# Gate tiles of chunk 0 behind the small projection, weight transfers on GpSimd's queue, and another order model

**Profile.** One profiled execution on the slowest core, in us unless ns is written; L12 is line 12 of the kernel. 1 busy time (PEld: TensorE's weight loads), 2 busy tenths in 40 slices (PEclk: granted clock), 3 DMA queues, 4 the chain that ended last, 5 costly groups with the idle time before them and its releaser, 6 DMA issues.

```text
span 3222.4 us, 53746 instructions; the slowest of 8 cores (3196.0 to 3222.4 us)
## 1 busy us (share of the span) xinstructions
PE 2065.4 (64%) x18464; PEld 1412.8 (44%) x18464; DVE 2146.1 (67%) x1818; ACT 1790.8 (56%) x3003; POOL 298.8 (9%) x564
## 2 busy tenths in 40 slices
PE   1443544444443658985868975868876868759768
PEld 0232222233332445652455642555644555536657
DVE  2005997545456979998997898887989887940020
ACT  1115885345245757876847676848678658621222
POOL 1110000000000011110101100111100101101111
PEclk9666666677776779997989986989987989969889
DMA  7766665868893687784787775686765676615655
GB/s 130 167 154 153 169 171 146 192 179 224 203 241 101 202 257 216 239 247 135 212 245 216 220 205 148 194 255 198 217 193 159 171 220 185 189 55 186 201 177 190
DMA packets 355980, 609.05 MB, mean 189 GB/s; under 512 B 42218, under 2 KB 216746, under 8 KB 355714
## 3 DMA queue, kind: packets, MB, share of 16 engines
q1 hardware_dynamic: 275860, 330.20, 36.9%
q0 software_dynamic: 79856, 275.42, 30.2%
HBM read 462.13 MB, written 80.97 MB: 169 GB/s over the span
## 4 chain that ended last, share of the span: by engine, by line
PE 24%; DMA 24%; issue 14%; DVE 14%; SPq 13%; ACT 10%; DVEq 0%; ACTq 0%; POOLq 0%
PE PB L1370 11%; DMA d_xin<-xh 7%; DVE U L778 5%; PE PB L1417 5%; SPq L390 4%; SPq L473 3%; ACT dA L1097 3%; DVE U L794 3%; DMA DXR<-DX 3%; DMA fw<-d_win 2%; DMA wp_sb<-wp 2%; PE FB L1266 2%; DMA fxn<-d_xs 1%; DMA out<-XR 1%; ACT L1194 1%
## 5 line engine op out<-in xcount | busy, mean ns | idle before, releaser
L778 DVE TENSOR_TENSOR_SCAN U<-dA,U 128x3088 bf16<-128x3088 f32 (+1 forms) x192 | 1127.8, 5874 | 59.5 <-ACT dA L1097 59.5
L1097 ACT ACTIVATE dA<-DXR,Aq 128x384 f32<-128x384 f32 (+1 forms) x1536 | 760.5, 569 | 267.9 <-DVE U L778 137.7
L1370 PE MATMUL PB<-wp_sb,hT 128*128 128x256 bf16 x5120 | 618.1, 281 | 154.6 <-DMA hT<-d_yg 96.8
L1370 PEld LDWEIGHTS PB<-wp_sb,hT 128*128 128x128 bf16 x5120 | 513.7, 101 | 237.8 <-issue 164.8
L1417 PE MATMUL PB<-xnP,wp_sb 128*128 128x384 bf16 (+1 forms) x3072 | 528.3, 319 | 44.0 <-ACT hT L1194 43.5
L1266 PE MATMUL FB<-fxn,fw 128*128 128x384 bf16 (+1 forms) x1536 | 347.8, 388 | 234.0 <-DMA fw<-d_win 135.4
L1417 PEld LDWEIGHTS PB<-xnP,wp_sb 128*128 128x128 bf16 x3072 | 307.5, 101 | 215.5 <-issue 72.8
L762 DVE TENSOR_TENSOR U<-DXR,bcB_sb 128x3072 bf16<-128x3072 bf16 (+1 forms) x192 | 301.8, 1575 | 147.5 <-DMA DXR<-DX 122.1
L631 POOL DMA_DIRECT2D wp_sb<-d_wp x392 | 206.9, 528 | 1792.8 <-PE PB L1417 1032.9
L1266 PEld LDWEIGHTS FB<-fxn,fw 128*128 128x128 bf16 x1536 | 170.9, 118 | 381.2 <-issue 328.7
L794 DVE TENSOR_TENSOR U<-U,bcC_sb 128x3072 bf16<-128x3072 bf16 (+1 forms) x192 | 302.2, 1574 | 0.3
(11 more groups left out here) (115 smaller groups left out, 1923.5 us busy)
## 6 DMA issues: line engine op xcount, KB each, us to landing
wp_sb<-d_wp POOLq DMA_DIRECT2D x392, 512.0 KB, 4.9
DXR<-DX SPq DMA_DIRECT2D x256, 288.0 KB, 5.8
fw<-d_win SPq DMA_DIRECT2D x160, 256.0 KB, 4.9
wp_sb<-d_qv POOLq DMA_DIRECT2D x60, 512.0 KB, 5.0
x<-d_xin SPq DMA_DIRECT2D x256, 99.0 KB, 3.1
DXR<-DX SPq DMA_DIRECT2D x128, 192.0 KB, 4.3
wp_sb<-wp POOLq DMA_DIRECT2D x40, 512.0 KB, 12.6
d_wp<-wp_sb SPq DMA_DIRECT2D x40, 512.0 KB, 11.0
```

The costliest lines, as they stand in the source:

```text
L778: ve.tensor_tensor_scan(out=u, data0=dA[:, p % 2, 0:8 * (T + 2)], data1=u, initial=0.0, op0=ALU.mult, op1=ALU.add).then_inc(*at("scan", p))
L1097: a = ac.activation(out=seg(dA, p % 2, T)[:, 4 * h + j, 2:T + 2], in_=DXR[:, p % 3, h, 0:T], func=AF.Exp, scale=Aq[:, col:col + 1])
L1370: m = te.matmul(out=PB[:, b, q2 * 256:(q2 + 1) * 256], lhsT=lhs(pc * 8 + kk, j), rhs=w[:, kk * 256:(kk + 1) * 256], start=(pc == 0 and kk ...
```

**Old kernel.**

| what | value |
|---|---|
| time, three runs | 3225.43, 3236.39 (median), 3237.60 us |
| the profiled execution | 3223.93 us, span of the slowest core 3222.4 us |
| spans of the eight cores | 3196.0 to 3222.4 us |
| TensorE busy (matmul) | 2065.4 us, 64% |
| VectorE busy | 2146.1 us, 67% |
| ScalarE busy | 1790.8 us, 56% |
| first and last scan start | 275.9 and 2824.7 us |
| VectorE by 40 slices, busy tenths | 2005997545456979998997898887989887940020 |
| TensorE by 40 slices, busy tenths | 1443544444443658985868975868876868759768 |
| DMA by 40 slices, busy tenths | 7766665868893687784787775686765676615655 |

**Reference program.**

```python
x = x + mamba(layernorm(x))      # 8 batches, 2048 tokens, width 1024
x = x + ffn(layernorm(x))        # width 4096, exact gelu, plus a rank-4 update
                                 # built from tokens 1..16
x = x + block_attention(layernorm(x))   # 16 heads, blocks of 64 tokens
x = x + ffn(layernorm(x))

def mamba(x):
    xn = layernorm(x) * gamma + beta
    xin, z = split(xn @ W_in.T + b_in)          # 2 x 2048 channels
    xc = silu(conv15(xin) + conv_b)             # depthwise, causal
    dt_low, B, C = split(xc @ W_x.T)            # 64, 16, 16: the small projection
    delta = softplus(dt_low @ W_dt.T + b_dt)
    h[t] = h[t-1] * exp(delta[t] * A) + delta[t] * B[t] * xc[t]   # 16 states
    y = sum_n(h * C) + xc * D
    return x + (y * silu(z)) @ W_out.T + b_out
```

**Change tried.** Chunk 0's F computes all 16 x tiles and convolutions first, then the small projection, then the 16 z tiles; later chunks keep their order. In chunk 0 the convolved half and the gate half of a tile are stored and loaded by separate transfers, and the small projection reads both halves of its input into hT, with no wait between them; the first loads of chunk 0's P into hT wait for it. The stores of cast weights and the loads of fw and cw move from SyncE's queue to GpSimd's; a store stands two casts behind its cast. The planner models transfers as sharing one pipe, with a length for each kind, adds margins and has other biases, window and step durations. ScalarE's steps of S change places: a softplus step now comes ahead of each exponential half rather than behind.

```diff
+PIPE = {"wp": 1.8, "wc": 5.0, "wt": 1.8, "fc": 2.6, "ws": 0.9, "cc": 1.3, "cs": 0.5, "fw": 0.9, "cw": 0.45, "rp": 2.0,
+        "x4": 1.4, "xst": 0.35, "xss": 0.6, "zss": 0.3, "xl": 0.6, "zl": 0.3, "xrl": 2.0, "bcB": 1.4, "bcC": 1.4, "ys": 0.35,
+        "yt": 2.2, "fx": 1.8, "xr": 1.8, "xo": 1.8}
+
+
+def landing(gives, end, pipe):
+
+    for n in {g[0].rstrip("01234") for g in gives}:
+        pipe = max(pipe, end) + PIPE.get(n, 0.3)
+    return pipe + 2.0, pipe
...
-    BIAS = {"SP": {"F": 0.65, "S": -1.25, "P": 0.0}, "POOL": {"F": 0.0, "P": 0.6}, "DVE": {"F": -0.6, "S": 0.65, "P": -1.75},
-            "ACT": {"F": -0.1, "S": 0.35, "P": 0.05}, "PE": {"F": 1.4, "S": -0.15, "P": 0.9}}
+    BIAS = {"SP": {"F": -0.9, "S": -1.2, "P": -1.2}, "POOL": {"F": -0.1, "P": 0.1}, 
+            "DVE": {"F": 0.35, "S": 1.7, "P": -1.5}, "ACT": {"F": -0.1, "S": 0.2, "P": 0.25}, "PE": {"F": -0.5, "S": -1.1, "P": -0.2}}
+    MARGIN = {"SP": {"F": 2, "S": 1, "P": 0}, "POOL": {"F": 0, "P": 0}, 
+              "DVE": {"F": 1, "S": 0, "P": 0}, "ACT": {"F": 0, "S": 0, "P": 0}, "PE": {"F": 0, "S": 1.3, "P": 1}}
...
-                    if when[n] > t:
-                        t = when[n]
+                    if when[n] + MARGIN[e][s] > t:
+                        t = when[n] + MARGIN[e][s]
                 if ok:
                     extra = 1.5 if (st["set"] is not None and table[e] is not None and st["set"] != table[e]) else 0.0
-                    cand.append((t, pos[(e, s)][i] + 0.2 * extra, s, extra))
+                    cand.append((t, pos[(e, s)][i] + 0.07 * extra, s, extra))
             if not cand:
                 continue
             t0 = min(c[0] for c in cand)
-            c = min((c for c in cand if c[0] <= t0 + 0.4), key=lambda c: c[1])
+            c = min((c for c in cand if c[0] <= t0 + 0.843), key=lambda c: c[1])
...
+        moved = [g for g in st["gives"] if e in ("SP", "POOL")]
+        if moved:
+            land, pipe = landing(moved, end, pipe)
         for g in st["gives"]:
-            when[g] = end + (2.6 if e in ("SP", "POOL") else 0.1)
+            when[g] = land if moved else end + 0.1
...
-    ftiles = [("x", 0)]
+    late = [("x", 0)]
     for c in range(16):
         if c < 15:
-            ftiles.append(("x", c + 1))
-        ftiles.append(("z", c))
-    fidx = {t: i for i, t in enumerate(ftiles)}
+            late.append(("x", c + 1))
+        late.append(("z", c))
+    FT = [[("x", c) for c in range(16)] + [("z", c) for c in range(16)]] + [late] * (NCH - 1)
+    fidx = [{t: i for i, t in enumerate(f)} for f in FT]
...
-            def wload(i):
-                n = 32 * k + i
-                sl = n % NFW
-                kind, c = ftiles[i]
-                row = c if kind == "x" else 16 + c
-                if k == 0:
-                    sy.wait_ge(*sv("fc%d" % sl, 0, i))
-                    sy.dma_start(out=d_win[row, :, :], in_=fw[:, sl, :]).then_inc(*at("ws%d" % sl, 0, i, by=16))
-                else:
-                    pk, pi = divmod(n - NFW, 32)
-                    sy.wait_ge(*sv("fm", pk, *ftiles[pi]))
-                    if pk == 0:
-                        sy.wait_ge(*sv("ws%d" % sl, 0, pi))
-                    if k == 1:
-                        sy.wait_ge(*sv("ws%d" % (i % NFW), 0, i))
-                    sy.dma_start(out=fw[:, sl, :], in_=d_win[row, :, :]).then_inc(*at("fw%d" % sl, k, i, by=16))
-
-            def cload(c):
-                sl = c % 2
-                if k == 0:
-                    sy.wait_ge(*sv("cc%d" % sl, 0, c))
-                    sy.dma_start(out=d_cw[c, :, :], in_=cw[:, sl, :]).then_inc(*at("cs%d" % sl, 0, c, by=16))
-                else:
-                    if c >= 2:
-                        sy.wait_ge(*sv("fm", k, "c", c - 2))
-                    else:
-                        sy.wait_ge(*sv("fm", k - 1, "c", c + 14))
-                    if k == 1:
-                        sy.wait_ge(*sv("cs%d" % sl, 0, c))
-                    sy.dma_start(out=cw[:, sl, :], in_=d_cw[c, :, :]).then_inc(*at("cw%d" % sl, k, c, by=16))
...
-            i = 0
-            if k:
-                for i in range(2):
-                    wload(i)
-                    yield k, 0.06
-                i = 2
-                cload(0)
-                yield k, 0.06
-            else:
-                wload(0)
-                i = 1
-                yield k, 0.06
+            def xc_store(c):
+                sy.wait_ge(*sv("sc", 0, c))
+                sy.dma_start(out=d_xs[c, :, 0:T], in_=xs[:, c % 2, 0:T]).then_inc(*at("xss%d" % (c % 2), 0, c, by=16))
+                yield 0, 0.06
+
+            def z_store(c):
+                sy.wait_ge(*sv("sz", 0, c))
+                sy.dma_start(out=d_xs[c, :, T:2 * T], in_=xs[:, c % 2, T:2 * T]).then_inc(*at("zss%d" % (c % 2), 0, c, by=16))
+                yield 0, 0.06
+
             yield from x4_load(0)
             for c in range(16):
-                for _ in range(2):
-                    if i < 32:
-                        wload(i)
-                        i += 1
-                        yield k, 0.06
-                if k == 0:
-                    cload(c)
-                    yield k, 0.06
-                elif c < 15:
-                    cload(c + 1)
-                    yield k, 0.06
                 if c < 15:
                     yield from x4_load(c + 1)
-                yield from xs_store(c)
-            while i < 32:
-                wload(i)
-                i += 1
-                yield k, 0.06
+                yield from (xs_store(c) if k else xc_store(c))
             for h in range(2):
-                if h == 0:
-                    sy.wait_ge(*sv("fm", k, "z", 15))
+                if h == 0 or k == 0:
+                    if k:
+                        sy.wait_ge(*sv("fm", k, "z", 15))
                     sy.wait_ge(*sv("xss0", k, 14))
                     sy.wait_ge(*sv("xss1", k, 15))
                 else:
                     sy.wait_ge(*sv("xpa", k))
-                sy.dma_start(out=fxn[:, :, 0:T],
+                sy.dma_start(out=fxn[:, :, 0:T] if k else hv(T)[:, 8 * h:8 * h + 8, :],
                              in_=bass.AP(d_xs.tensor, h * 8 * 128 * 2 * LT + 2 * t0, [[2 * LT, 128], [128 * 2 * LT, 8], [1, T]])
-                             ).then_inc(*at("xrl", k, h, by=16))
+                             ).then_inc(*at("xrl%d" % h, k, by=16))
                 yield k, 0.06
             sy.wait_ge(*sv("proj", k))
             sy.dma_start(out=d_rows[:, t0:t0 + T], in_=bcr[:, 0:T]).then_inc(*at("rows", k, by=16))
             yield k, 0.06
+            if k == 0:
+                for c in range(16):
+                    yield from z_store(c)
...
+            n = 2 * T if k else T
+            sy.dma_start(out=XS[:, g % 3, 0:n], in_=d_xs[c, :, 2 * T0[k]:2 * T0[k] + n]).then_inc(*at("xl%d" % (g % 3), g, by=16))
+
+        def z_load(g):
+            T = chunks[0]
+            sy.wait_ge(*sv("zss%d" % (g % 2), 0, g))
+            sy.dma_start(out=XS[:, g % 3, T:2 * T], in_=d_xs[g, :, T:2 * T]).then_inc(*at("zl%d" % (g % 3), g, by=16))
...
-        pos = [0]
-
-        def pieces(k, n):
-
-            for _ in range(n):
-                i = pos[0]
-                if i >= len(plist):
-                    return
-                kk, kind, m = plist[i]
-                sl = i % NW
-                first = kk == 0 and kind != "1b" and kind != "2b"
-                if first:
-                    sy.wait_ge(*sv("wc%d" % sl, i))
-                    dst = psrc(kind, m, d_wp, d_qv)
-                    sy.dma_start(out=dst, in_=wp[:, sl, :]).then_inc(*at("wt%d" % sl, i, by=16))
-                pos[0] += 1
-                yield k, 0.06
-
         for k in range(NCH):
...
-        for i in range(32):
-            kind, c = ftiles[i]
+        def cast(i):
+            kind, c = FT[0][i]
+            sl = i % NFW
             if i >= NFW:
-                gp.wait_ge(*sv("fm", 0, *ftiles[i - NFW]))
-                gp.wait_ge(*sv("ws%d" % (i % NFW), 0, i - NFW))
-            gp.dma_start(out=fw[:, i % NFW, :], in_=h_win[c if kind == "x" else 16 + c, :, :]).then_inc(*at("fc%d" % (i % NFW), 0, i, by=16))
-            yield 0, 1.0
-            if i % 2 == 0:
-                c = i // 2
-                if c >= 2:
-                    gp.wait_ge(*sv("fm", 0, "c", c - 2))
-                    gp.wait_ge(*sv("cs%d" % (c % 2), 0, c - 2))
-                gp.dma_start(out=cw[:, c % 2, :], in_=h_cw[c, :, :]).then_inc(*at("cc%d" % (c % 2), 0, c, by=16))
-                yield 0, 1.0
+                gp.wait_ge(*sv("fm", 0, *FT[0][i - NFW]))
+                gp.wait_ge(*sv("ws%d" % sl, 0, i - NFW))
+            gp.dma_start(out=fw[:, sl, :], in_=h_win[c if kind == "x" else 16 + c, :, :]).then_inc(*at("fc%d" % sl, 0, i, by=16))
+
+        def keep(i):
+            kind, c = FT[0][i]
+            sl = i % NFW
+            gp.wait_ge(*sv("fc%d" % sl, 0, i))
```

(143 more changed lines are left out.)

**After the run.** The edit saved 1.2% of the run time.

The kernel after takes 3188.4, 3192.4 (median) and 3197.9 us, and its ratio to the kernel before is 0.9876, with a 95% interval of 0.9835 to 0.9916: it is 1.2% faster, about 40 us. Runs in which one die ran at a lower clock are left out of all ratios and times here, and where the profiled execution was such a run, only the other die's four cores are read.

A forecast was written before the change was run, and what follows sets the result against it. Until chunk 0's scan the kernel was taken as bound by a chain through SyncE's queue, in chunk 0's packed-weight pass by a store and cast chain. Sum: 3236 - 10 - 35 - 20, about 3170 us, range 3075 to 3275.

The forecast's parts named there:

- The front: Before chunk 0's scan: weight issues off SyncE's queue (25 us) and overlapping small-projection loads; first scan 30 us earlier.
- What of it reaches the end: Of the earlier first scan, 10 us kept; returning gate tiles push chunk 1's projections back by more than 30 us.
- Chunk 0's first pass through the packed weights: From 805 to 1050 us: stores two casts behind and a planned order win back 35 of VectorE's 110 idle us.
- SyncE's queue: Later chunks: the queue, shorter without the weight and convolution copies, may give some 20 us.
- The other side: GpSimd's in-order queue: projection load stuck behind a packed weight's wait, chunk 1 50 us late, 3285 us; slower: 0.23.

**Why the prediction was right in direction and half wrong in its reasons.**

The main cause of the measured 1.2% is the planner. The kernel before with the new planner and nothing else runs at 0.9845 of its time (0.9824 to 0.9865), no less gain than the full change at 0.9876 (0.9835 to 0.9916); the changed kernel with the old planner runs at 1.0226. The forecast was 3170 us, a gain of 66 us, in a range of 3075 to 3275; the measured median is 3192 us, and by the ratio the gain is about 40 us (27 to 53 by the interval). The direction and the range held. Step by step (times inside the kernel are medians of the cores in one profiled execution of each kernel):

**The front.** It was forecast that the first scan would start 30 us earlier, 25 us because the weight issues leave SyncE's queue and 5 us because the two loads of the small projection overlap. Measured: 26 us earlier. The size was about right, and by luck, since the reasons were not. A channel tile of chunk 0 takes 8.1 us from store to store of xh, 10.7 before. With the gate tiles put back between the convolutions and the weight transfers left on GpSimd's queue it takes 10.3 us; with the gate tiles late and the weight transfers put back on SyncE's queue it takes 7.8 us, and the first scan starts at 237 us, 10 us earlier than in the changed kernel. So it is the gate tile, with its own weight transfer, that had to leave the round, which the forecast named and put at nothing; the move of the weight issues alone is worth little there. The overlapping loads gave 3 us: from the issue of the first to the end of the small projection it takes 8 us, and took 11. But the last tile's way from its store of xh to that issue is 4 us longer (19 instead of 15 us). And 9 of the 35 us won up to the end of the projection are lost before the first scan, where the first load of DXR takes 9.6 us to land instead of 5.3.

**What of it reaches the end.** 10 us were kept, and no run shows them. The first scan of chunk 1 starts at 558 us before and after. With the gate tiles put back in their old place in the changed kernel, the first scan started 24 us later and the kernel took 0.9864 of the time before (0.9837 to 0.9890), the same as with them late. The estimate of 4 to 5 us for a gate tile was right (75 us for the 16, behind the small projection), and chunk 1's projections end at 514 us instead of 493, 22 us later where over 30 were forecast. But chunk 0's scans were taken to last 225 us; they last 269 us before and 306 us after, and end 11 us later. Part of the longer time goes with the late gate tiles, as VectorE waits 10 us for the projections whose biases it completes; its wait for the exponentials of the scan (21 us, 10 before) does not, since it is 27 us with the gate tiles back. Every kernel measured with ScalarE's new step order and the new planner has it (20 us or more), and the planner alone with the old step order does not (8 us).

**Chunk 0's first pass through the packed weights.** 35 us were expected back from the 110 idle us of VectorE between 805 and 1050 us. VectorE got 67 us of that stretch filled, but P did not get shorter: from the load of its second half to its end it takes 593 us, and took 579. This is the step that failed. The idle time was read as a cost of the cast and store chain, which was followed to the end of P; what the new order put into it was the scans of chunk 1. They now end 107 us earlier, at 1049 us. That the chain ran through a cast of 12.6 us and a store of 9.4 us did not mean that VectorE could only go on when they were done. The kernel's own edits seem to cost here: with the planner alone P's chunk 0 ends at 1147 us, in the changed kernel at 1167 us, and neither putting the gate tiles back (1162 us) nor the weight transfers (1170 us) wins that back. ScalarE's new step order, which all three share, was not tried by itself.

**SyncE's queue.** 20 us were to come in the later chunks from a shorter queue. The later chunks did give 41 us: from the end of P's chunk 0 to the end of the kernel it takes 2010 us instead of 2051. The planner alone, with every weight transfer left on SyncE's queue, gives 30 us in the same place (2021 us), so most of it is not the queue's. With the weight transfers put back in the changed kernel it takes 2032 us there, and that kernel took 3207.6 and 3223.3 us, so a term of 10 to 25 us for the queue is neither shown nor excluded. P's chunk 1 loads its second half 10 us instead of 29 us behind the end of chunk 0's P, because the tiles are ready. P of chunk 3 takes 425 instead of 446 us and P of chunk 4 359 instead of 370 us (load of the second half to end). P of chunks 1, 2 and 5 is within 4 us of what it was, and 13 us are lost again between the later chunks. That chunks 3 and 4 gain because the scans run ahead and leave P alone sooner is not shown, but one run fits it: with the transfer model alone the lead of the scans, 75 us in chunk 1, is gone by the end of chunk 3's, and the later chunks take 2054 us, as before.

**Where the larger gain went.** VectorE's last scan ends 70 us earlier (2745 against 2814), the kernel only 32 us (3177 against 3209). From chunk 1 on P sets the end, and its chunk 0 is 9 us later rather than earlier. The 107 us won in chunk 1's scans are slack against P, except where P had waited for them or competed with them.

**What within the planner does it.** The transfer model alone gives 0.9938, the biases and margins alone 1.0101, both together 0.9845. So the biases and margins pay only with the transfer model: alone they move the scans of chunk 1 ahead at the cost of P, whose chunk 0 then ends 42 us later. The transfer model alone gains 19 us up to the end of P's chunk 0 and nothing behind it. The obvious mechanism, that stores of cast weights block SyncE's queue (it waited 111 us there), was tried with the order held on every other engine: the wait left SyncE's queue, another of 115 us for VectorE's DX took its place, GpSimd's queue waited 112 us at the same stores, and the time stayed at 1.0002 (0.9980 to 1.0025). Which single pairs of steps matter stays open.

**The other side.** The rival story was a projection load stuck behind a packed weight on GpSimd's queue, which would have made chunk 1 50 us late. TensorE's waits from 560 to 1170 us before, against which this can be held:

```profile
PE FB L1266 <- DMA fw<-d_win: 72.5, 10, 21.5
PE PB L1370 <- DMA wp_sb<-wp: 45.3, 9, 24.1
```

After the change its largest wait for fw or wp in that stretch is 6.3 us, so that queue starves nobody. The loads keep their time on it (KB each, median us to landing, over the whole span):

```profile
fw<-d_win POOLq DMA_DIRECT2D x160, 256.0 KB, 5.0
...
wp_sb<-wp POOLq DMA_DIRECT2D x40, 512.0 KB, 14.2
```

The loads of fw took 4.9 us from SyncE's queue and take 5.0 us from GpSimd's. The Trainium skill, page "DMA: Bandwidth & Descriptors", section "Issuing engines are not separate DMA queues", says that transfers started by different engines run on the same 16 DMA engines, and that using several only saves the time to issue; by that, the trace agrees.

**What to carry to other kernels.**

When streams share engines that run in order, find the stream that ends last and count a gain only where that stream had waited or competed for an engine; here 107 us won in one chunk's scans were worth 41 us at most. If a host program fixes the order, let it count with late transfers (a cast landed in 12 to 14 us, planned as 2.6; here they were modelled as sharing one pipe) before the biases are tuned, and try the planner by itself before crediting the kernel's own edits. A long wait at one place of an in-order queue is not yet a price: remove it with the order held and see whether another takes its place.

**What the runs showed that was not expected.**

A wait of 111 us could be taken off SyncE's queue with no effect at all (1.0002), and an earlier start of the scans by 24 us made no difference that the times show (0.9876 against 0.9864). A change of order alone, with the same instructions, moved this kernel over 3%: 0.9876 with the new planner and 1.0226 with the old one.
